# Rope moved into the pipeline step of the RMS norm, and loads and context maxima rearranged

### What is the reference?

```python
def _L0_attn_ref(x, Wq, Wk, Wv, Wproj, lq1, lk1, lq2, lk2):
    q = (x @ Wq.T).reshape(B, T, 2 * H, hd)
    k = (x @ Wk.T).reshape(B, T, 2 * H, hd)
    v = (x @ Wv.T).reshape(B, T, H, 2 * hd)
    cos, sin = rope_tables(T, hd, x.dtype)
    q = apply_rotary(rmsnorm(q), cos, sin)
    k = apply_rotary(rmsnorm(k), cos, sin)
    ...
    attn = attn[:, :, 0] - lam * attn[:, :, 1]      # of two causal softmaxes
    out = jnp.einsum('bhqk,bhkd->bhqd', attn, v)
    out = layernorm(out) * (1.0 - LAMBDA_INIT)
    return out.reshape(B, T, C) @ Wproj.T

x = x + _L0_attn_ref(_layernorm(x), Wq, Wk, Wv, Wproj, lq1, lk1, lq2, lk2)
x = x + _L0_xattn_ref(_layernorm(x), ctx_1024, ctx_1024, W1, b1, W2, b2, ln_gamma, ln_beta)
x = x + _L0_ffn_ref(_layernorm(x), rhs)
```

### What does the change do?

Rope of tile t runs in step t+3, behind its RMS norm, so q and k of tile t are turned in step t+4 and the phase has 12 steps where it had 13. On DVE the sine part stands behind lo_tile; on POOL the factors of the layer norm stand ahead of the cosine part. x tiles 2 to 5 are issued together, tiles 6 and 7 behind weight matrices 3 and 4, none of them in the step loop; the context tiles come later. Each context tile's maximum goes to a column of its own, two tiles a step in steps 4 to 7; one reduction joins them, PE turns the column and DVE reduces it, in place of POOL's partition_all_reduce.

```diff
@@ -228,7 +228,7 @@
         stats, moments, var_eps, neg_mean, rstd, shift = (
             sb("stats", [P, 6]), sb("moments", [P, 2, 2]), sb("var_eps", [P, 1]), sb("neg_mean", [P, 1]),
             sb("rstd", [P, 2]), sb("shift", [P, 2]))
-        tile_max, square_sum, rms, rms_inv = sb("tile_max", [P, 1]), sb("square_sum", [P, G]), sb("rms", [P, G]), \
+        tile_max, square_sum, rms, rms_inv = sb("tile_max", [P, TILES]), sb("square_sum", [P, G]), sb("rms", [P, G]), \
             sb("rms_inv", [P, G])
 
         a = Arena(shared)
@@ -311,7 +311,7 @@
             "moments_ready factors_ready xn_ready tile_max_ready ctx_max_ready xT_ready xT_hi xT_lo qk_ready v_ready "
             "v_copied squares_ready sums_ready rms_ready rms_inv_ready qkn_ready cos_ready sin_ready qkr_ready "
             "qkT_ready qkT_hi qkT_lo")
-        ctx_reduced, gain_chain = sems("ctx_reduced gain_chain")
+        ctx_turned, gain_chain = sems("ctx_turned gain_chain")
         qk_loaded = [sem(f"qk_loaded{i}") for i in range(5)]
         (scored, expd, multiplied, o_copied, summed, sums_copied, sums_turned, inv_ready, inv_lam_ready,
          o_turned, scaled, combined) = sems(
@@ -351,22 +351,21 @@
         def half_loads(i):
             return 16 * (i // 4 + 1)
 
-        NORM, TURN, QKV_LAG, RMS, ROPE, OUT = 0, 1, 2, 3, 4, 5
+        NORM, TURN, QKV_LAG, RMS, ROPE, OUT = 0, 1, 2, 3, 3, 4
         PROJECT_STEPS = TILES + OUT
         TWO_BANKS = TILES + TURN - OUT
         ATTENDING = TILES - 2
 
         def slots_after(s):
 
-            return {PROJECT_STEPS - 3: range(0, 4), PROJECT_STEPS - 2: range(4, 8),
-                    PROJECT_STEPS - 1: range(8, SLOTS)}.get(s, ())
-
-        RHS_OUT = PROJECT_STEPS - 4
+            return {PROJECT_STEPS - 2: range(0, 4), PROJECT_STEPS - 1: range(4, SLOTS)}.get(s, ())
+
+        RHS_OUT = TILES + 1
         LATE, FIRST = 3, 2
 
         def context_tiles(s):
 
-            return {FIRST: (0,), FIRST + 1: (1, 2), FIRST + 2: (3, 4)}.get(s, (s,) if s < TILES else ())
+            return (2 * (s - CT), 2 * (s - CT) + 1) if CT <= s < TILES else ()
 
         def late_halves(s):
 
@@ -437,14 +436,16 @@
             load_matrix(1)
             load_matrix(2)
             sp.dma_start(rope_sb, rope.rearrange("(a p) t d -> p a t d", p=P)).then_inc(rope_loaded, 16)
-            for t in range(2, 4):
+            for t in range(2, 6):
                 load_x(t)
+            load_matrix(3)
+            load_x(6)
+            load_matrix(4)
+            load_x(7)
             for t in range(4):
                 load_ctx(t)
-            load_matrix(3)
+            load_matrix(5)
             sp.dma_start(rhs_turned, rhs_t.rearrange("(a p) c -> p a c", p=P)).then_inc(rhs_loaded, 16)
-            for i in range(4, 6):
-                load_matrix(i)
             for i, row in enumerate((lq1, lk1, lq2, lk2)):
                 sp.dma_start(lam_in[:, i], row.partition_broadcast(P)).then_inc(lam_loaded, 16)
             for i, row in enumerate((gamma, beta, b1, b2)):
@@ -471,7 +472,7 @@
             def load_context(u_):
                 slot = u_ % 2
                 if u_ < 2:
-                    sp.wait_ge(ctx_max_ready, TILES + 1)
+                    sp.wait_ge(ctx_max_ready, 1)
                 reached(sp, v_lo, u_ - 1)
                 sp.dma_start(c_sb[:, slot], context[u_ * P:(u_ + 1) * P, :]).then_inc(c_loaded[slot], 16)
                 reached(sp, kT_lo, u_ - 1)
@@ -491,12 +492,11 @@
 
             for s in range(PROJECT_STEPS):
                 if 4 <= s < TILES:
-                    load_x(s)
                     load_ctx(s)
                 if s == PROJECT_STEPS - 3:
                     for p in range(3):
                         load_qk(p)
-                if s == PROJECT_STEPS - 1:
+                if s == PROJECT_STEPS - 2:
                     load_qk(3)
                 if s == TILES + 1:
                     for u_ in range(2):
@@ -575,9 +575,16 @@
                                         qkr[:, t % 2, n * C + g * P:n * C + (g + 1) * P], ident[:, :])
                 last.then_inc(qkT_ready, 1)
 
+            def turn_context_max():
+
+                pe.wait_ge(ctx_max_ready, 1)
+                pe.wait_ge(v_copied, 2)
+                pe.transpose(w_ps[:, 0:P], ctx_max[:, :].broadcast_to([P, P]), ident[:, :]).then_inc(ctx_turned, 1)
+
             def rhs_integers(half_):
 
                 pe.wait_ge(rhs_chain, 6 + half_)
+                pe.wait_ge(gain_chain, 1)
                 dst = w_ps.bitcast(F16)
                 for a_ in range(2):
                     for c in range(KC):
@@ -778,6 +785,8 @@
                     project_v(s - QKV_LAG)
                 if 0 <= s - OUT < TWO_BANKS:
                     turn_qk(s - OUT, 1)
+                if s == TILES:
+                    turn_context_max()
                 if s in (RHS_OUT, RHS_OUT + 1):
                     rhs_integers(s - RHS_OUT)
                 if s == RHS_OUT + 2:
@@ -871,7 +880,7 @@
             def hi_values(u_):
                 act.wait_ge(c_loaded[u_ % 2], 16 * (u_ // 2 + 1))
                 if u_ == 0:
-                    act.wait_ge(gain_chain, 6)
+                    act.wait_ge(gain_chain, 7)
                 act.activation(v_ctx[:, 0, u_], c_sb[:, u_ % 2], ACT.Copy, scale=gain[:, :]).then_inc(v_hi, 1)
 
             def hi_keys(u_):
@@ -949,7 +958,7 @@
                     normalise_tile(s)
                 if 0 <= s - OUT:
                     hi_qk(s - OUT, 1)
-                if s == TILES + 1:
+                if s == TILES + 2:
                     act.wait_ge(lam_chain, 4)
                     act.activation(lam_exp[:, :], lam_sum[:, :], ACT.Exp).then_inc(lam_chain, 1)
                 for n in slots_after(s):
@@ -1007,6 +1016,7 @@
                 slot = t % 4
                 dve.wait_ge(x_loaded[slot], 16 * (t // 4 + 1))
                 reached(dve, xn_ready, t - 1)
+                reached(dve, moments_ready, 2 * t)
                 dve.bn_stats(stats[:, :], x_sb[:, slot]).then_inc(moments_ready, 1)
                 dve.wait_ge(moments_ready, 2 * t + 1)
                 dve.bn_aggr(moments[:, t % 2], stats[:, :]).then_inc(moments_ready, 1)
@@ -1014,11 +1024,11 @@
             def context_max(t):
                 slot = t % 4
                 dve.wait_ge(ctx_loaded[slot], 16 * (t // 4 + 1))
-                dve.wait_ge(ctx_max_ready, t + 1)
-                dve.tensor_reduce(tile_max[:, :], ctx_sb[:, slot], AX, ALU.max, apply_absolute_value=True
+                dve.tensor_reduce(tile_max[:, t:t + 1], ctx_sb[:, slot], AX, ALU.max, apply_absolute_value=True
                                   ).then_inc(tile_max_ready, 1)
-                dve.wait_ge(tile_max_ready, t + 1)
-                dve.tensor_tensor(ctx_max[:, :], ctx_max[:, :], tile_max[:, :], ALU.max).then_inc(ctx_max_ready, 1)
+                if t == TILES - 1:
+                    dve.wait_ge(tile_max_ready, TILES)
+                    dve.tensor_reduce(ctx_max[:, :], tile_max[:, :], AX, ALU.max).then_inc(ctx_max_ready, 1)
 
             def lo_tile(t):
                 dve.wait_ge(xT_hi, t + 1)
@@ -1072,17 +1082,19 @@
 
             def make_gain():
 
-                dve.wait_ge(ctx_reduced, 1)
+                dve.wait_ge(ctx_turned, 1)
+                dve.tensor_reduce(ctx_top[:, :], w_ps[:, 0:P], AX, ALU.max).then_inc(gain_chain, 1)
+                dve.wait_ge(gain_chain, 1)
                 dve.tensor_scalar(ctx_top[:, :], ctx_top[:, :], 2.0 ** -100, None, ALU.max).then_inc(gain_chain, 1)
-                dve.wait_ge(gain_chain, 1)
+                dve.wait_ge(gain_chain, 2)
                 dve.tensor_scalar(power[:, :].bitcast(I32), ctx_top[:, :].bitcast(I32), 0x7F800000, None, ALU.bitwise_and
                                   ).then_inc(gain_chain, 1)
-                dve.wait_ge(gain_chain, 2)
+                dve.wait_ge(gain_chain, 3)
                 dve.reciprocal(power_inv[:, :], power[:, :]).then_inc(gain_chain, 1)
                 dve.tensor_scalar(gain_inv[:, :], power[:, :], 1.0 / CTX_TOP, None, ALU.mult).then_inc(gain_chain, 1)
                 dve.tensor_scalar(score_scale[:, :], power[:, :], CTX_SCALE / CTX_TOP, None, ALU.mult
                                   ).then_inc(gain_chain, 1)
-                dve.wait_ge(gain_chain, 5)
+                dve.wait_ge(gain_chain, 6)
                 dve.tensor_scalar(gain[:, :], power_inv[:, :], CTX_TOP, None, ALU.mult).then_inc(gain_chain, 1)
 
             def invert(p):
@@ -1285,7 +1297,6 @@
                         scale_product(t)
                 attend(n)
 
-            dve.memset(ctx_max[:, :], 0.0).then_inc(ctx_max_ready, 1)
             measure_tile(0)
             lo_half(0)
             lo_tile(0)
@@ -1296,8 +1307,6 @@
             for m in range(3, QKV):
                 lo_half(m)
             for s in range(FIRST, PROJECT_STEPS):
-                if 0 <= s - ROPE < TILES:
-                    sine_part(s - ROPE)
                 if s < TILES:
```

(10 more changed lines are left out.)

### What does the profiler show before the change?

The page is one execution under the profiler, slowest core; times in us unless marked ns, Lnnn a source line. Parts: engine busy times, 40 slices in busy tenths (PEclk is TensorE's granted clock), DMA queues, the critical chain, the costliest instruction groups (busy, mean ns, idle before and its releaser), DMA issues.

```text
span 558.9 us, 6900 instructions; the slowest of 8 cores (540.3 to 558.9 us)
## 1 busy us (share of the span) xinstructions
PE 452.5 (81%) x2240; PEld 204.4 (37%) x2240; DVE 368.9 (66%) x645; ACT 203.7 (36%) x394; POOL 236.7 (42%) x284
## 2 busy tenths in 40 slices
PE   2880785882989999899988999999966697999634
PEld 1340342442343443233344444444322354555311
DVE  3743997965756667464674587877786555465894
ACT  3441342352556665443623325325421122221100
POOL 2112453307646666665444561736363232022133
PEclk9996798786687888788999999999999699999976
DMA  8977004064348431211201001020001200000001
GB/s 226 311 179 172 1 2 113 0 166 98 114 123 190 121 82 51 77 38 39 75 2 52 25 1 56 21 57 20 1 1 38 74 2 1 0 1 0 2 19 56
DMA packets 34179, 36.43 MB, mean 65 GB/s; under 512 B 5472, under 2 KB 23904, under 8 KB 34144
## 3 DMA queue, kind: packets, MB, share of 16 engines
q1 hardware_dynamic: 34144, 36.00, 24.0%
HBM read 29.69 MB, written 6.29 MB: 64 GB/s over the span
## 4 chain that ended last, share of the span: by engine, by line
PE 44%; DVE 21%; issue 12%; POOL 10%; DMA 5%; ACT 4%; SPq 4%; POOLq 0%; DVEq 0%; ACTq 0%
PE bank L685 9%; PE bank L697 8%; PE bank L625 8%; PE bank L713 7%; DMA shared<-in_x 4%; POOL attend_sb L967 4%; PE bank L611 3%; PE bank L676 3%; DVE small L1171 2%; POOL head_fac L1399 2%; POOL o_all L1387 1%; DVE shared L1056 1%; DVE shared L1038 1%; PE bank L637 1%; SPq L424 1%
## 5 line engine op out<-in xcount | busy, mean ns | idle before, releaser
L842 ACT ACTIVATE attend_sb<-bank 128x512 f32<-128x512 f32 (+1 forms) x192 | 84.2, 491 | 107.1 <-PE bank L613 68.1
L967 POOL TENSOR_TENSOR attend_sb<-attend_sb 128x512 f32<-128x512 f32 (+3 forms) x80 | 83.5, 1043 | 54.9 <-ACT attend_sb L842 37.7
L625 PE MATMUL bank<-attend_sb,v_all 128*64 128x512 f32 (+3 forms) x384 | 93.1, 567 | 1.9 <-ACT attend_sb L848 0.7
L967 DVE TENSOR_TENSOR attend_sb<-attend_sb 128x512 f32<-128x512 f32 (+3 forms) x80 | 57.3, 717 | 20.4 <-ACT attend_sb L842 13.2
L611 PE MATMUL bank<-attend_sb 128*128 128x512 f16 (+1 forms) x192 | 58.7, 360 | 8.2 <-issue 3.9
L548 PE MATMUL bank<-shared 128*128 128x512 f16 x192 | 48.7, 416 | 3.5 <-DVE shared L1025 3.5
L1416 POOL TENSOR_TENSOR small<-small,eps 128x1 f32<-128x1 f32 x32 | 7.5, 234 | 92.6 <-DVE small L1173 92.6
L611 PEld LDWEIGHTS bank<-attend_sb 128*128 128x128 f16 x192 | 18.9, 102 | 45.9 <-issue 21.6
L697 PE MATMUL bank<-shared 128*128 128x512 f16 x144 | 33.2, 389 | 0.2 <-DVE shared L1165 0.2
L713 PE MATMUL bank<-shared 128*128 128x512 f16 x144 | 32.1, 379 | 0.0
L625 PEld LDWEIGHTS bank<-attend_sb,v_all 128*64 128x64 f32 x384 | 20.8, 145 | 29.8 <-issue 27.6
(11 more groups left out here) (183 smaller groups left out, 874.9 us busy)
## 6 DMA issues: line engine op xcount, KB each, us to landing
attend_sb<-qk_scratch SPq DMA_DIRECT2D x160, 64.0 KB, 2.0
shared<-in_ctx SPq DMA_DIRECT2D x16, 256.0 KB, 7.0
qk_scratch<-shared SPq DMA_DIRECT2D x16, 256.0 KB, 3.4
shared<-in_x SPq DMA_DIRECT2D x14, 256.0 KB, 4.2
attend_sb<-in_L_xattn_W_t SPq DMA_DIRECT2D x4, 512.0 KB, 14.9
shared<-in_ctx_t SPq DMA_DIRECT2D x8, 256.0 KB, 5.6
out<-shared SPq DMA_DIRECT2D x6, 256.0 KB, 2.0
attend_sb<-in_L_attn_Wq_t SPq DMA_DIRECT2D x2, 512.0 KB, 6.6
```

The lines of the kernel that those rows point to most:

```text
L625: last = pe.matmul(o_ps[m * VD:(m + 1) * VD, q0:CHUNK], v_all[:, j, h * VD:(h + 1) * VD], probs_of(p, j, m), start=(j == 0), stop=(j == ke ...
L842: act.activation(probs_of(p, j, m), s_ps(n)[:, span(p, j):CHUNK], ACT.Exp, scale=MAP_SCALE).then_inc(expd, 1)
L967: eng.tensor_tensor(acc, acc, probs_of(p, j, m), ALU.add).then_inc(added[m], 1)
```

### How fast was the old version?

| what | before |
|---|---|
| median of 3 runs | 562.28 us (560.75 to 564.2) |
| the profiled execution | 560.7 us |
| its span, slowest core (core 7) | 558.9 us |
| spans of the eight cores | 540.3 to 558.9 us |
| mean granted clock of core 7's PE, of full speed | 0.884 |
| busy: PE, DVE, POOL, ACT | 81%, 66%, 42%, 36% |
| core 7, 40 to 52 us: PE busy, granted clock | 2.50 of 12 us, 0.74 |
| core 7, 64 to 75 us: PE, DVE busy | 10.41, 10.90 of 11 us |
| core 7, 92 to 106 us: PE busy, granted clock | 6.47 of 14 us, 0.63 |
| core 7, 119 to 131 us: PE, DVE busy | 4.83, 2.62 of 12 us |
| core 7, 180 to 559 us: PE busy | 328.86 of 379 us |

### What was predicted before the run?

DVE's list was taken to set the projection step, with PE-bound attention behind it unchanged. Gains of 12, 5, 7, 2 and 3 us make 29, less 4 for sines and 1 for clock: 538 us, range 528 to 549.

### What happened to the run time?

The edit saved 3.5% of the run time.

| kernel | time, us | ratio to before (95% interval) |
|---|---|---|
| before | 563.18 | |
| changed | 549.11 | 0.9654 (0.9582 to 0.9727) |
| before, beside the second measurement | 553.65 | |
| changed, measured a second time | 528.45 | 0.9555 (0.9538 to 0.9571) |

The 549.11 us is a median over four executions, two of which (554.85 and 555.37 us) had the clock of a die disturbed; the ratio goes by the other two, 542.55 and 543.36 us. The change takes 19.5 us by the first measurement (563.18 x 0.0346) and 24.6 us by the second (553.65 x 0.0445). Both measurements are of one and the same kernel; how they differ is the last experiment's subject.

A forecast was written before the change was run, and what follows sets the result against it.

The forecast's parts named there:

- the loads: Projection phase: x issued early ends DVE's wait ahead of tile 4's statistics, 12 us, and for the last x, 5 us.
- the maxima: Projection phase: dropping POOL's all-reduce gains 7 us, dropping DVE's running maximum from each step 2 us.
- The second stop: Projection phase: the last x tile, issued in the step loop behind the stores of q and k; removing it gains 5 us.
- the all-reduce: POOL's list in the projection phase: 7.84 us of its stop lie on the chain; replacing it gains 7 us.
- the running maximum: DVE in the projection steps: 1.88 us for one column goes, against a second tile maximum in some steps; gains 2 us.
- The rope: Projection steps: sine and cosine start together behind the RMS norm, costing 4 us; one step less gains 3 us.
- held sines: DVE in the projection steps: two sines held about 1 us by POOL in each of 8 steps, 4 us net lost.
- a step less: End of projection and first attention slots: one step less to drain, with less turning between slots, gains 3 us.
- The clock: Attention: it starts at a lower granted clock, which takes 1 us of the gain back.
- The way to be slower: Projection: rope inside one step holds PE 4 us longer in 8 steps, clock falls, 570 us; slower by over 1%: 0.02.

The follow-up runs named there:

- the last experiment: The changed kernel, unedited, measured again beside the kernel before and the rope alone: 528.45 us, ratio 0.9555 (0.9538 to 0.9571).

### Why was the prediction right, and where it was not?

The forecast was 24 us less than the 562.28 us of before, at 538 us. The first measurement gave 19.5 us less and the second 24.6 us, so direction and size were right. The main cause is the end of the stops in the projection phase, ahead of attention: DVE's two waits for x, and POOL's all-reduce. The kernel before with the new load order alone took 13.6 us less (ratio 0.9755), with the context maxima alone 13.3 us less (0.9761), and with the rope's move alone 2.4 us more (1.0044). The product of the three ratios is 0.9564, and the whole change measured 0.9555 in the second measurement. That they agree so closely is partly luck: the first two are known to some 3 and 2 us, and the parts act on each other, as the point on the rope shows. That the sum came near is partly luck too: the loads were priced 3.4 us too high, the maxima 4.3 us too low. Attention takes the earlier start over: on core 7 the first score came 19.3 us earlier and the end 18.1 us earlier.

Point by point:

- **The loads, forecast 17 us (12 and 5), measured 13.6.** The mechanism was right: the statistics of tile 4 no longer wait 13.89 us for x. The term was too large for two reasons that the rows show. The second stop was priced at 5 us, from the 5.30 us that the chain of waits put on the last x, while DVE stood idle for it 3.90 us. And the context tiles moved with the loads: steps 5 to 7 now reduce two each where one had been reduced. In the kernel with the loads alone such a step lasted 12.27 us against 11.27. An estimate from these rows, 13.89 and 3.90 less 3 times 1.00, is 14.8 us.
- **The maxima, forecast 9 us (7 for the all-reduce, 2 for the running maximum), measured 13.3.** This is the step mis-sized most. The 7 us came from the 7.84 us that the chain of waits put on the all-reduce. The chain names what came last at each moment and doesn't price the whole stop. POOL had stood idle 5.71 us ahead of the 0.38 us all-reduce as well as 10.73 us behind it. A better price was in DVE's rows: the last two sums of squares stood at 115.79 and 135.13 us, 19.34 us apart. With the maxima alone changed they stand at 113.41 and 122.74, 9.33 us apart: 10.0 us for this stop. Ahead of it only 2.4 us were gained (115.79 less 113.41). DVE's running maximum had been held beside POOL in four steps, for 1.88 us where it takes 0.16, so some 6.9 us of holding went; but DVE then waited 6.7 us in six places for ACT's high halves of q and k, against 1.7 us in two before. So on this core the 2 us put on the running maximum were about right, and the miss is the all-reduce. The running maximum wasn't tried by itself.
- **The rope, forecast as 4 us lost to held sines and 3 us won by a step less, measured 2.4 us lost with the rope's move alone, and nothing to within 3 us with the rest of the change in place.** The net was near, but both parts were too small. The sines (the rope's part on DVE) rose from 1.28 to 3.06 us a step, 1.8 us where about 1 had been forecast; the split of a weight half, beside POOL's sum, rose from 2.40 to 2.99 us. With the rope put back, the first score came at 107 to 113 us and not at 119. Against that, the last tile's rope and turn no longer stand between attention's slots. A pair of attention took 7.18 us from the start, while with the rope put back three pairs took 8.65 to 9.54 us, and in the kernel before 8.87 to 9.27; with the rope's move alone it was 7.18 us too. The part from the first score to the end was 404 to 407 us with the rope moved and 408 to 415.5 with it put back. The two kernels' ratios are 0.9555 and 0.9553 (0.9498 to 0.9608). The 2.4 us of the rope's move alone can't be put down to the sines: in that kernel DVE waited 20.7 us for x, 2.9 us longer than in the kernel before, and the new order of loads removes this wait.
- **The clock, forecast as 1 us taken back: the term that failed in the first measurement.** All eight cores then ran the first 120 us of attention at a granted clock of 0.77 to 0.81; in the second measurement of the same kernel at 0.92 to 1.00. That is 8.17 us a pair against 7.18 on core 1, and some 14 us on the part behind the first score (417-422 us against 404-407). In the profile of the kernel before only cores 6 and 7 were low in attention, and the next slowest core was only 4.1 us shorter (core 3, 554.8 us). From the first measurement to the second the kernel before fell by 9.5 us (563.18 to 553.65) and the changed one by 14.5 (543.0, the mean of 542.55 and 543.36, to 528.45). The 5 us between them are the difference of 19.5 and 24.6. What sets the low clock off stays open.
- **The way to be slower** (norm, sine, cosine, sum and turn in one step hold PE 4 us more a step, 570 us) didn't happen. A step did grow, from 9.95 us with the rope put back to 12.34 us between two successive layer-norm statistics on core 7. That is what DVE was held (1.8 us on the sines, 0.6 on the weight half); the turn stands a step later, behind two projections.

What holds the sines is shown by where they stand beside POOL's cosine part, a TENSOR_TENSOR of 2.35 us. They take 1.28 us wherever they don't overlap it, in three orders: before, with the rope put back, and with the sines behind the weight half (there for the first six tiles). They take 3.05 to 3.08 us in the steps in which they start some 0.44 us inside it, in the changed kernel and with the rope's move alone. In the kernel before, the sines of the last tile but one start at 131.76 us, just ahead of POOL's operation at 131.80: they take 3.44 us, and POOL's operation grows to 2.86. This agrees with the Trainium skill, SBUF — State Buffer, section "Who interferes with whom", by which a DVE instruction with two SBUF inputs contends with a GpSimd instruction that reads SBUF, over ports that are locked exclusively. In the changed kernel the sines of 55.49 us end 1.15 us behind the cosine part's end at 57.40 us, about their own 1.28 us. The same section has a DVE instruction with at most one SBUF input, outside the modes that use both ports, not contend, which agrees too: DVE's subtraction from a PSUM bank, 54.89 to 55.57 us, ran beside the start of that cosine part in its usual 0.68 us.

### What carries over to other kernels?

Price a stop by the distance between two successive marks of the engine that sets the step, with and without the stop, not by the piece of the chain of waits that bears its name. When two engines can hold each other, look at which operation will start beside which in the new order: one line moved behind another brought the sines of six tiles from 3.06 back to 1.28 us. Look then for the next wait: with the sines moved, DVE waited 5.3 us for context tiles, and the whole time showed no clear gain. Shortening a pipeline by a step pays where its drain runs under the next phase (here some 5 us over the first four pairs of attention), and that has to be weighed against what it puts side by side in every step.

### What did the runs show of the hardware?

A library function on POOL cost far more than its 0.38 us. The trace of the kernel before has a change of POOL's configuration ahead of it:

```profile
L1472 POOLq MODIFY_POOL_CONFIG  x2: 13/13/13, 110.0 to 110.0; - x2
L1472 POOL PARTITION_ALL_REDUCE ctx_top<-ctx_max x1: 377/377/377, 115.7 to 115.7; - x1
```

It is issued at 110.0 us, and the function runs at 115.7 us; the next instruction starts at 126.86 us. The Trainium skill, GPSIMD Engine Reference, section 2.1 "Instruction dispatch", gives about 6 us for loading such code ahead of its first call. The 5.71 us ahead agree. The 10.73 us behind come on top, and this trace doesn't say what they are made of; with the loads alone changed they were 8.34 us, and with the rope's move alone 7.44.

The granted clock has a flat level of 0.81 that can last over 100 us: on core 7 of the changed kernel it stood in every 10 us from 130 to 250 us. In attention it fell on pairs of cores (6 and 7 of the kernel before, and of the kernels with the loads or the maxima alone changed), on all eight, or on none; the changed kernel had it on all eight in one profile and on none in another. The Trainium skill, TensorE: Matmul & The Clock Gate, section "Seeing it yourself", has a current limit of 13/16 that takes a whole die. The level agrees with the trace. That a whole die goes together does not, and the measurement decides: in the kernel before, cores 4 and 5 showed 0.96 from 160 to 200 us while 6 and 7 of the same die showed 0.81 and 0.79, and over the whole span 0.927 and 0.916 against 0.888 and 0.884.
